# Convolution taps of VectorE ahead of TensorE's in two alternating PSUM banks, bias products on array halves, in an attention block on eight cores

## What was changed

VectorE now makes its five taps of blocks 2 to 4 first, into a PSUM bank, and TensorE adds its four onto them (`start=False`). The blocks take `psM0` and `psM1` in turn, and ScalarE copies the finished sum of blocks 1 to 4 to `conv`. Four of the twenty warm-up products write zeros to both banks, so that they are open for adding. The sum of keys and tokens, which lives in `psM0`, starts only after the last convolution block has been copied. The bias of the projection is held in rows 0, 32 and 64, 96, so that its four products go over 64 rows each, alternately in the two halves of the array. The order of calls changes on all four engines, in the first part and, call by call, to the end; of those orders only the first part is shown.

```diff
         def conv_ready(eng, b):
 
-            if PE_TAPS[b] == 9:
-                eng.wait_ge(S["conv_copied"], sum(PE_TAPS[i] == 9 for i in range(b + 1)))
+            if PE_TAPS[b]:
+                eng.wait_ge(S["conv_copied"], sum(PE_TAPS[i] > 0 for i in range(b + 1)))
             else:
                 eng.wait_ge(S["conv_step"], vector_done(b, vector_taps(b) - 1))
...
                 def warm_up():
                     pe.wait_ge(S["zeros_done"], 1)
-                    for _ in range(WARM):
+                    for bank in psM:
+                        for u in range(2):
+                            ins = mm(bank[:, u * D:(u + 1) * D], zeros[:, 0:P], zeros[:], start=(u == 0), stop=True, skip_group_check=True)
+                    ins.then_inc(S["banks_opened"], 1)
+                    for _ in range(WARM - 4):
                         mm(psX[1][:, 0:D], zeros[:, 0:P], zeros[:], start=True, stop=True)
...
                     dy, dx = divmod(k, 3)
                     if k == 9 - PE_TAPS[b]:
                         pe.wait_ge(S[f"x_in{last_load(max(b - 1, 0))}"], 16)
-                        used = [i for i in range(b) if PE_TAPS[i]]
-                        if used and PE_TAPS[used[-1]] == 9:
-                            pe.wait_ge(S["conv_copied"], sum(PE_TAPS[i] == 9 for i in used))
-                        elif used:
-                            pe.wait_ge(S["conv_step"], vector_done(used[-1], vector_taps(used[-1]) - 1))
+                        if vector_taps(b):
+                            pe.wait_ge(S["conv_step"], vector_done(b, vector_taps(b) - 1))
+                        elif b > 1 and PE_TAPS[b - 2]:
+                            conv_ready(pe, b - 2)
                     pe.wait_ge(S["diag_done"], k - 9 + max(PE_TAPS) + 1)
-                    ins = mm(psM[1][:, 0:rows * W].rearrange("p (r w) -> p r w", w=W), diag[:, k, :],
-                             xpad[:, first + dy:first + dy + rows, dx:dx + W], start=(k == 9 - PE_TAPS[b]), stop=(k == 8), skip_group_check=True)
+                    ins = mm(psM[b % 2][:, 0:rows * W].rearrange("p (r w) -> p r w", w=W), diag[:, k, :],
+                             xpad[:, first + dy:first + dy + rows, dx:dx + W], start=False, stop=(k == 8), skip_group_check=True)
                     if k == 8:
                         ins.then_inc(S["taps_done"], 1)
...
                     pe.wait_ge(S["biases"], 1)
-                    for j in range(2):
-                        for u in range(2):
-                            ins = mm(psP[j][:, u * D:(u + 1) * D], unit_rows[:], proj_bias[:], start=False, stop=True, skip_group_check=True)
-                        ins.then_inc(S["proj_done"], 1)
+                    for u in range(2):
+                        for j in range(2):
+                            part = slice(j * C, (j + 1) * C)
+                            ins = mm(psP[j][:, u * D:(u + 1) * D], unit_rows[part, :], proj_bias[part, :], start=False, stop=True,
+                                     skip_group_check=True)
+                            if u == 1:
+                                ins.then_inc(S["proj_done"], 1)
...
                 def keys_tokens(a, j):
-
+                    if a == 0 and j == 0:
+                        conv_ready(pe, len(PE_TAPS) - 1)
...
@@ TensorE, the order of the first part
                 convolve(1, 2)
                 conv_bias()
                 convolve(1, 3)
+                spread_rows(0, "consts", 0)
                 convolve(1, 4)
+                spread_rows(1, "consts", 0)
                 convolve(1, 5)
+                project(0, "consts", 0, "consts", 0)
                 convolve(1, 6)
                 convolve(1, 7)
                 convolve(1, 8)
-                spread_rows(0, "consts", 0)
+                project(1, "ssq_done", 1, "ssq_done", 2)
                 convolve(2, 5)
-                project(0, "consts", 0, "consts", 0)
                 convolve(2, 6)
                 convolve(2, 7)
                 convolve(2, 8)
-                spread_rows(1, "consts", 0)
-                project(1, "ssq_done", 1, "ssq_done", 2)
+                project(2, "ssq_done", 3, "ssq_done", 4)
                 convolve(3, 5)
-                project(2, "ssq_done", 3, "ssq_done", 4)
                 convolve(3, 6)
+                transpose_x(0, 0, "rows_spread", 2)
+                transpose_x(0, 1, "consts", 0)
                 convolve(3, 7)
                 convolve(3, 8)
                 project(3, "ssq_done", 5, "ssq_done", 6)
-                transpose_x(0, 0, "rows_spread", 2)
-                transpose_x(0, 1, "consts", 0)
                 convolve(4, 5)
+                transpose_x(1, 0, "xTlo_done", 1)
+                transpose_x(1, 1, "xTlo_done", 2)
+                logits(0, 0, "rows_spread", 3)
+                logits(0, 1, "biases", 1)
+                project(4, "ssq_done", 7, "ssq_done", 8)
                 convolve(4, 6)
                 convolve(4, 7)
                 convolve(4, 8)
-                project(4, "ssq_done", 7, "ssq_done", 8)
-                transpose_x(1, 0, "xTlo_done", 1)
-                logits(0, 0, "rows_spread", 3)
-                logits(0, 1, "biases", 1)
-                transpose_x(1, 1, "xTlo_done", 2)
+                transpose_x(2, 0, "xTlo_done", 3)
+                transpose_x(2, 1, "xTlo_done", 4)
                 project(5, "ssq_done", 9, "ssq_done", 10)
-                transpose_x(2, 0, "xTlo_done", 3)
                 logits(1, 0, "shift_done", 1)
-                transpose_x(2, 1, "xTlo_done", 4)
                 logits(1, 1, "shift_done", 2)
-                transpose_x(3, 0, "xTlo_done", 5)
-                transpose_x(3, 1, "xTlo_done", 6)
                 logits(2, 0, "shift_done", 3)
                 logits(2, 1, "shift_done", 4)
                 project(6, "ssq_done", 11, "ssq_done", 12)
+                transpose_x(3, 0, "xTlo_done", 5)
+                transpose_x(3, 1, "xTlo_done", 6)
                 keys_tokens(0, 0)
                 keys_tokens(0, 1)
...
                 def bias_columns():
                     act.wait_ge(S["cols_in"], 16)
                     act.wait_ge(S["const_step"], 2)
-                    for part in (0, 32):
+                    for part in (0, 32, 64, 96):
                         ins = fn(bias_cols[0:C, part:part + 1], cols[0:C, CONVB:CONVB + 1], ACT.Copy)
                     ins.then_inc(S["bias_cols_done"], 1)
...
                     act.wait_ge(S["taps_done"], sum(PE_TAPS[i] > 0 for i in range(b + 1)))
                     if b > 2:
                         act.wait_ge(S["proj_done"], 4 * (b - 3) + 4)
-                    fn(conv[:, max(b - 1, 0) % 2, at:at + rows * W], psM[1][:, 0:rows * W], ACT.Copy).then_inc(S["conv_copied"], 1)
+                    fn(conv[:, max(b - 1, 0) % 2, at:at + rows * W], psM[b % 2][:, 0:rows * W], ACT.Copy).then_inc(S["conv_copied"], 1)
...
@@ ScalarE, the order of the first part
                 load_columns()
+                early_gelu()
+                bias_columns()
                 diagonal(0)
                 diagonal(1)
                 diagonal(2)
-                bias_columns()
                 diagonal(3)
                 diagonal(4)
                 diagonal(5)
                 diagonal(6)
+                take_rows(0)
                 diagonal(7)
+                take_rows(1)
                 diagonal(8)
-                take_conv(1)
-                take_rows(0)
-                early_gelu()
                 gelu_y(0, 0)
                 gelu_y(0, 1)
                 square_y(0, 0)
                 square_y(0, 1)
-                high_wo()
-                take_rows(1)
+                take_conv(1)
+                high_weights()
                 gelu_y(1, 0)
                 gelu_y(1, 1)
                 square_y(1, 0)
                 square_y(1, 1)
-                high_weights()
-                gelu_y(2, 0)
-                gelu_y(2, 1)
-                square_y(2, 0)
-                square_y(2, 1)
                 norm_z(0, 0)
+                take_conv(2)
                 norm_z(0, 1)
                 norm_z(0, 2)
-                gelu_y(3, 0)
+                gelu_y(2, 0)
                 norm_z(0, 3)
-                square_y(3, 0)
+                square_y(2, 0)
+                gelu_y(2, 1)
...
                     win = xpad[:, first + dy:first + dy + rows, dx:dx + W]
                     acc = conv[:, max(b - 1, 0) % 2, :].rearrange("p (r w) -> p r w", w=W)[:, at:at + rows, :]
-                    part = psM[1][:, 0:rows * W].rearrange("p (r w) -> p r w", w=W) if PE_TAPS[b] else acc
+                    part = psM[b % 2][:, 0:rows * W].rearrange("p (r w) -> p r w", w=W) if PE_TAPS[b] else acc
                     if k == 0:
                         dve.wait_ge(S["cols_in"], 16)
                         dve.wait_ge(S[f"x_in{last_load(max(b - 1, 0))}"], 16)
                         if PE_TAPS[b]:
```

(224 more changed lines are left out.)

342 lines of the change are left out of this document (153 added, 189 removed).

## The program it belongs to

```python
def tokens(x, conv_w, conv_b, proj_w, proj_b, norm_w):      # x: (4, 64, 64, 64)
    y = depthwise_conv_3x3(x, conv_w) + conv_b              # each of 64 channels
    y = einsum("bhwc,vc->bhwv", y, proj_w) + proj_b         # 64 -> 256
    y = gelu(y.reshape(B, h * w, 256))
    return y * rsqrt(mean(y * y, -1) + 1e-4) * norm_w

def attention(x, Wq, bq, Wk, bk, Wv, bv, Wo, bo):           # 16 heads of 16
    q, k, v = heads(x @ Wq + bq), heads(x @ Wk + bk), heads(x @ Wv + bv)
    q, k = softmax(q, -1), softmax(k, -1)
    d_inv = 1 / (q * k.sum(-2)).sum(-1)
    y = (q @ (k.T @ v)) * d_inv + q
    return y @ Wo + bo

h = tokens(x, ...)                                          # (4, 4096, 256)
h = h + attention(layernorm(h), ...)
h = h + ffn(layernorm(h), ...)   # LN, ternary w1 (256 -> 1024), GELU, LN, ternary w2 (1024 -> 256)
```

## Baseline

| | before |
|---|---|
| median of 3 runs | 224.02 us (224.01 to 224.21) |
| profiled execution's own time | 223.96 us |
| its span, slowest core | 222.2 us (cores 221.1 to 222.2) |
| TensorE busy | 210.3 us, 95% |
| VectorE busy | 184.3 us, 83% |
| ScalarE busy | 158.5 us, 71% |
| GpSimd busy | 131.0 us, 59% |
| chain that ended last | PE 82%, DVE 13%, issue 3%, ACT 1% |
| granted TensorE clock | full in all slices |

### One profiled run, no edit

One profiled execution on the slowest core, in us unless ns is written; L12 is line 12 of the kernel. 1 busy time (PEld: TensorE's weight loads), 2 busy tenths in 40 slices (PEclk: granted clock), 3 DMA queues, 4 the chain that ended last, 5 costly groups with the idle time before them and its releaser, 6 DMA issues.

```text
span 222.2 us, 4359 instructions; the slowest of 8 cores (221.1 to 222.2 us)
## 1 busy us (share of the span) xinstructions
PE 210.3 (95%) x1450; PEld 162.6 (73%) x1450; DVE 184.3 (83%) x381; ACT 158.5 (71%) x369; POOL 131.0 (59%) x220
## 2 busy tenths in 40 slices
PE   7997979989999999999899999999999999999974
PEld 5753446777889888888578767888877778767764
DVE  2807699999999797998899797889989799878774
ACT  4277897998887999402315259997989696999840
POOL 3018997889889968440392998956591807440040
PEclk9999999999999999999999999999999999999999
DMA  6996000000000000000000000000002000200202
GB/s 144 269 296 227 10 1 1 0 3 0 3 0 0 1 3 1 0 3 0 0 0 3 0 1 3 1 0 4 0 0 97 0 0 3 97 0 3 94 0 97
DMA packets 4108, 7.61 MB, mean 34 GB/s; under 512 B 499, under 2 KB 2677, under 8 KB 3830
## 3 DMA queue, kind: packets, MB, share of 16 engines
q1 hardware_dynamic: 3936, 7.31, 10.6%
q10 hardware_dynamic: 150, 0.02, 0.1%
HBM read 5.23 MB, written 2.10 MB: 33 GB/s over the span
## 4 chain that ended last, share of the span: by engine, by line
PE 82%; DVE 13%; issue 3%; ACT 1%; POOL 0%; DVEq 0%; ACTq 0%; POOLq 0%
PE psM L366 13%; PE psP L477 12%; PE psK L357 11%; PE psM L498 10%; PE psX L485 6%; PE psM L312 5%; PE psK L457 4%; PE psK L436 3%; PE psP L328 2%; DVE psM L1503 2%; DVE mx L1537 2%; PE psX L280 2%; DVE stA L1511 2%; PE psX L466 2%; PE psX L340 2%
## 5 line engine op out<-in xcount | busy, mean ns | idle before, releaser
L477 PE MATMUL psP<-w1T,xs 128*128 128x512 f16 x128 | 31.7, 379 | 0.0
L366 PE MATMUL psM<-xs,e_keys 128*128 128x256 f32 x128 | 29.3, 381 | 0.0
L1671 DVE SCALAR_TENSOR_TENSOR e_keys<-psX,g2c,xs 128x512 f16<-128x512 f32 x32 | 23.7, 746 | 5.7 <-ACT xs L874 5.6
L357 PE MATMUL psK<-wqk_hi,xT_hi 128*128 128x256 f16 x96 | 26.2, 272 | 0.9 <-DVE xs L1632 0.5
L357 PE MATMUL psK<-wqk_hi,xT_lo 128*128 128x256 f16 x96 | 26.2, 273 | 0.0
L357 PE MATMUL psK<-wqk_lo,xT_hi 128*128 128x256 f16 x96 | 26.2, 272 | 0.0
L366 PEld LDWEIGHTS psM<-xs,e_keys 128*128 128x128 f32 x128 | 23.6, 190 | 3.1 <-POOL e_keys L1188 0.2
L861 ACT ACTIVATE late<-psP,gelu_scale 128x512 f32<-128x512 f32 x32 | 22.0, 689 | 5.3 <-PE psP L477 4.7
L1589 DVE COPY psP<-b_bc 128x512 f32<-128x512 f32 x32 | 21.8, 685 | 2.8 <-ACT late L861 2.6
L498 PE MATMUL psM<-w2T,xs 128*128 128x256 f16 x104 | 24.0, 273 | 0.0
L498 PE MATMUL psM<-w2T,e_keys 128*128 128x256 f16 x104 | 24.0, 273 | 0.0
(11 more groups left out here) (194 smaller groups left out, 558.4 us busy)
## 6 DMA issues: line engine op xcount, KB each, us to landing
late<-in_w SPq DMA_DIRECT2D x2, 1024.0 KB, 13.1
out<-y SPq DMA_DIRECT2D x6, 256.0 KB, 2.2
xpad<-in_x SPq DMA_DIRECT2D x3, 264.0 KB, 7.0
late<-in_wqk SPq DMA_DIRECT2D x1, 512.0 KB, 8.3
b_bc<-in_b SPq DMA_DIRECT2D x1, 512.0 KB, 10.8
out<-y SPq DMA_DIRECT2D x4, 128.0 KB, 1.8
xpad<-in_x SPq DMA_DIRECT2D x1, 330.0 KB, 3.0
wv<-in_wv SPq DMA_DIRECT2D x1, 256.0 KB, 7.6
```

The costliest lines, as they stand in the source:

```text
L357: ins = mm(dst, xa[:, a, h, tok], wa[:, h, w], start=(u == 0 and k == 0), stop=(k == len(parts) - 1), skip_group_check=True)
L366: ins = mm(psM[0][:, h * D:(h + 1) * D], e_keys[:, a % ER, t, h * P:(h + 1) * P], xs[:, a % XR, t, :], start=(a == 0 and t == 0 and h == 0 ...
L477: ins = mm(psP[s % 2][:], xa[:, h, t * P:(t + 1) * P], w1T[:, h, n], start=False, stop=(k == len(parts) - 1), skip_group_check=True)
L1671: stt(g_lo[:, c % HB, :], psX[c % 2][:], g2c[:, c:c + 1], g_hi[:, c % HB, :], ALU.mult, ALU.subtract).then_inc(S["glo_done"], 1)
```

## Forecast, written ahead of the run

The prediction took VectorE to bound the kernel up to 47.77 us, then almost only TensorE. From 224.0 us it took 2.5 us of idle time and 1.5 us of bias products, giving 220.0 us, between 217.6 and 222.8 us.

## On the chip

Run time stayed within half a per cent, down by 0.28%.

The kernel takes 223.13 us after the change, the median of 18 runs, against 224.01 us before: a ratio of 0.9972 (95% interval 0.9959 to 0.9985), or 0.6 us less by the ratio and 0.9 us by the medians. Forecast were 220.0 us, with a range from 217.6 to 222.8 us. One of the 18 runs was slow (255.81 us, four cores at a mean clock of 0.835 to 0.942); the ratios here leave such runs out, the medians hold them.

What follows compares the result with a forecast made beforehand.

Steps and rivals of the forecast that it cites:

- VectorE's work moved ahead: First 50 us: with its taps first, in a bank of their own, about 7 us of VectorE's work fill its idle hole.
- TensorE's idle time, 2.5 us expected back: Up to 50 us: of TensorE's 3.90 us of recorded idle time, 2.5 us was expected back.
- The halved bias products, 1.5 us expected: Projection rounds: bias products on two array halves save up to 0.27 us each, 2.1 us over eight, 1.5 us with waits.
- The order behind the first stage, priced at nothing: Behind 50 us: the new order of calls was priced at nothing, since TensorE is the chain there.
- The way to end slower that the prediction named: From 20 to 50 us: ScalarE's copies hold TensorE back and reordered end adds waits, some 226 us; slower by over 0.2%: 0.13.

## Review

### Why the prediction was wrong

The forecast was 220.0 us (217.6 to 222.8 us) from 224.0 us; measured were 223.13 us. The direction was right, the gain of 4.0 us was four times too large, and the time lies outside the range.

**The main cause: TensorE's granted clock falls to half, 1.2 GHz instead of 2.4, for 3 to 7 us between 11 and 18 us, in most cores, and this costs the slowest core about 1.8 us.** The prediction took the clock as full throughout, as it was in every slice before, and never asked what the new order would do to it. The new order puts three products that spread a single row over the partitions, 2.1 us in all, behind the fourth and fifth tap of TensorE's first block, right behind two more low products (64 rows and one row) for the bias. Cores at a mean clock of 0.998 or more had a median span of 219.2 us, those at 0.987 or less one of 221.1 us, and one of the latter was the slowest in every one of 17 runs; 109 of their 136 core executions lost the clock. In one core that lost it, four pieces of the chain from 10.8 us on took 5.19 us instead of 3.00 us. With the same products made over all 128 rows, the added rows being zeros, and the same order, 29 of 32 core executions kept the clock and the kernel took 220.89 us, ratio 0.9863 (0.9844 to 0.9883); about 0.7 us of that gain is not the clock, as the products themselves became shorter. The other way round, in the kernel before with only these products moved up, four of eight cores lost the clock near them. That kernel took 231.20 us, but about 2 us of this is the longer wait of VectorE in that order, and part is a second loss behind a wait of TensorE of 2.4 us.

High row products are not a full cure. With them and the old bias products one core of the profiled execution lost the clock at 9.7 us, before any row product, behind a wait of 0.94 us and the two low products for the bias row.

Not the cause were: TensorE's pause ahead of the first tap (with 28 warm-up products instead of 20 there was none, and all eight cores lost the clock: 223.37 us); the convolution's products around them (with the row products put behind the first block and the first projection the loss came at 15 to 18 us: 222.94 us, though there a wait of 1.56 us stands behind them too); the wait for ScalarE at 15 us by itself and the halved bias products (both are there in the run at 220.89 us).

TensorE was recorded as busy for every microsecond while the clock fell: 2.00 of 2.00 us from 10 to 12 us and from 12 to 14 us. The Trainium skill, TensorE: Matmul & The Clock Gate, "What's actually happening", tells of a monitor that sets the clock by how busy the array has been recently. The runs agree with that only if busy isn't the profile's busy share: that share was 1.00 ahead of the loss, and what was changed in the kernel that mostly kept the clock was the height of three products.

**VectorE's work moved ahead, as forecast; TensorE's idle time, 2.5 us expected back, gave only 1.4 us.** VectorE's wait for TensorE's taps went from 9.3 us to nothing, apart from 0.5 us for a bank. Between 20 and 50 us TensorE's idle time fell from 3.90 to 0.99 us. But in a core at full clock 1.5 us of waiting has come in at 15 to 17 us: ScalarE copies the finished sum of TensorE's own block only behind the first GELU (1.07 us) and its squares (1.58 us), and the next projection waits for that copy. From 10 to 50 us the idle time went from 3.9 to 2.5 us. So this term of the sum was 1.1 us too large.

**The halved bias products, 1.5 us expected: right in kind, somewhat less.** A round's four bias products take 0.22 us instead of 0.54 us. With the old products put back (in the kernel with high row products), cores at full clock were 1.2 us slower, not 8 x 0.32 = 2.6 us. Two things in the rows explain this. Four full-height products of this form take 0.44 us among their like (24 took 2.62 us), so 0.1 us of the 0.54 us was not their own, and the halves side by side take half of 0.44 us. And the products behind the halved ones now take longer: the products of keys and tokens behind the last round's bias took 1.92 us instead of 1.73 us, two taps of the convolution 1.92 us instead of 1.72 us. The Trainium skill, TensorE: Matmul & The Clock Gate, "The mechanism", lets products in different groups of rows overlap; the trace agrees, with these 0.22 us.

**The order behind the first stage, priced at nothing: 0.6 to 0.7 us too kind.** In a core at full clock the last product of keys and tokens ended at 90.14 + 6.91 = 97.05 us, against 100.77 us before, a lead of 3.7 us. That this is almost the forecast 4.0 us is in part luck: idle time and bias products account for 1.4 + 1.2 = 2.6 us of it, and the other 1.1 us of TensorE's time was in no term of the sum, nor was it traced. In another core the lead was 2.7 us; there the product that makes the bias row started 1.0 us later than before. At the end of the span the leads were 3.0 and 2.1 us. From that product to the end it now takes 121.9 and 121.7 us instead of 121.2 and 121.1 us. In the profiled core TensorE is recorded as busy nearly throughout (of 113 us, 110.3 us after and 110.5 us before), so the loss is spread thinly; which calls it comes from was not tried.

**The way to end slower that the prediction named, ScalarE's copies holding TensorE back, was real, with 2.2 us of waiting in cores at full clock; the clock it did not name.** Of the 2.2 us, 1.5 us is the copy behind the first squares, and 0.7 us one of the three new copies. Added up from measurements: 2.7 to 3.7 us from the first stage, less 0.6 to 0.7 us lost behind it, less 1.8 us for the slowest core's clock (221.4 us for the median of the slowest spans, against 219.6 us for the longest span at full clock), leave 0.2 to 1.3 us, and the medians differ by 0.9 us.

### What to carry to other kernels

Count the granted clock as part of the sum whenever a change reorders TensorE's work, above all in the first 30 us: a product of one row keeps the engine recorded as busy but can let the clock go, and on eight cores the one that loses it sets the time. If such products must stand together, make them full height with zeros, or spread them between full ones, as the kernel before has them; and look at each core's clock, not only at the slowest core's page, before a difference of one or two per cent is put down to the chain. To price a change on the chain, compare cores with the same clock. And look for new waits outside the stretch in which the old ones stood: 1.5 us of TensorE's idle time had only moved from 20 to 15 us.

### What the runs showed of the hardware

A one-row product between full-height ones costs more than a full-height one. With one-row products of 256 and 512 columns (f32) the pieces took 0.62, 0.43, 0.63 (the tap between), 1.05 and 0.63 us (the tap behind); with all 128 rows 0.43, 0.43, 0.43, 0.86 and 0.43 us. So each change of height cost about 0.2 us, and a low product next to a low one (0.43 us) nothing. The Trainium skill, TensorEngine Tiling (Array Packing), "Key Properties", says that changing the tiling mode drains TensorE. If a change of height is such a change of mode, the trace agrees, with about 0.2 us for each here; the product behind a pair of 64-row ones also took 0.2 us longer.

The clock is lost in a different place and for a different time in each core of the same run: after the change from 11 to 18 us in cores 0 and 7, from 12 to 16 us in cores 1, 4, 5 and 6, and not at all in cores 2 and 3. With eight more products of zeros between the low ones, 0.9 us of them, 37 of 80 core executions kept it, against 27 of 136 without.
